# First layer of a two-layer sequence model: another order of TensorE's products, and state blocks and scan outputs moved from VectorE to ScalarE

### What does this kernel compute?

```python
k = silu(conv4(x @ W_k)); q = silu(conv4(x @ W_q)); v = silu(conv4(x @ W_v))
# per head, in chunks: att is a solved triangular matrix, u = att @ v, w = att @ kb
def step(S, xs):
    q_i, k_i, u_i, w_i = xs
    local = where(strict, 0.0, q_i @ k_i.T)
    u_adj = u_i - w_i @ S
    o_i = q_i @ S + local @ u_adj
    return S + k_i.T @ u_adj, o_i
S, o = scan(step, S0, xs)
fir_s, fir_l = conv3(v), conv31(v)
gate_in = concat([x, fir_s, fir_l, delta_out], -1)
hid = gelu(gate_in @ W_fuse1 + b_fuse1)
p = weights of the four paths from hid @ W_fuse2
o = p0 * fir_s + p1 * fir_l + p2 * delta_out + p3 * v
out = rmsnorm(o) @ W_o
```

### Which lines change?

- TensorE: the projections run in the order k, k, q, q, v, v with the two q blocks exchanged; one q projection and one v projection move to other places between the block joins; the first two hidden products move from after the scan's first step to the end of `join`; the hidden products in `main` are spread otherwise between scan steps, and the products of the scan output (6 to 8) come before those of the long convolution (4 to 6).
- VectorE: the masked copy of the state (`S`) and the scaled scan output (`d_tok`) go. The state's off-diagonal blocks are set to zero once. The taps are split 24, 19, 25 where they were 20, 25, 23, and the statistics come at the head of `main` and not at the end of `join`.
- ScalarE: copies the state's two diagonal blocks, scales the output head by head, and transposes' copies alternate with these.
- GpSimd: the power of the norms is split into k and q, three operations where there were two.
- Memory: `w_tok` moves into the `hidT` tile, and `S` has two tiles of its own.

```diff
-PROJ = (2, 3, 0, 1, 4, 5)
+PROJ = (2, 3, 1, 0, 4, 5)
-FIR_EARLY = 20
+FIR_EARLY = 24
+FIR_JOIN = 19
...
-        S = [sb("S", [P, DB, P]), w_tok[1][:].rearrange("p (a c) -> p a c", a=DB)]
+        S = [sb(f"S{j}", [P, DB, P]) for j in range(2)]
+        w_tok = [hidT[:, 0, j * D:(j + 1) * D] for j in range(2)]
...
 # VectorE
-            def scan(d, t):
-                if t < NT - 1:
-                    dve.wait_ge(s_ps, d * 3 + t + 1)
-                    nc.vector.tensor_tensor(S[t % 2][:], bank(6, 0, D).rearrange("p (a c) -> p a c", a=DB), same_head, ALU.mult).then_inc(s_ready, 1)
-                dve.wait_ge(o_ps, d * 4 + t + 1)
-                nc.vector.tensor_tensor(by_head(d_tok[:, t, :]), by_head(bank(1, 0, D)),
-                                        spread(rs[d % 2][:, t, H:2 * H], 2, DK), ALU.mult).then_inc(d_ready, 1)
...
+                if e is not None:
+                    route_stats(e)
+                if nxt is not None:
+                    norm_stats(nxt)
                 if d is not None:
-                    scan(d, 0)
-                    last(5)
+                    last(2)
                     scan_u(d, 1)
                     last(5)
-                    scan(d, 1)
-                    last(5)
                     scan_u(d, 2)
-                    last(3)
-                    scan(d, 2)
                     last(5)
                     scan_u(d, 3)
+                    last(13)
...
 # ScalarE
+            def s_out(d, t):
+                act.wait_ge(s_ps, d * 3 + t + 1)
+                for a in range(2):
+                    q = slice(64 * a, 64 * a + 64)
+                    ins = nc.scalar.activation(S[t % 2][q, :, 64 * a:64 * a + 64], ps[q, 6, 0:D].rearrange("p (a c) -> p a c", a=DB)[:, :, 64 * a:64 * a + 64], ACT.Copy)
+                ins.then_inc(s_ready, 1)
+            def d_out(d, t, e):
+                act.wait_ge(o_ps, d * 4 + t + 1)
...
+                for h in range(H):
+                    at = h * DK
+                    ins = nc.scalar.activation(d_tok[:, t, at:at + DK], bank(1, at, at + DK), ACT.Copy, scale=rs[d % 2][:, t, H + h:H + h + 1])
+                ins.then_inc(d_ready, 1)
...
+                    s_out(d, 0)
+                    d_out(d, 0, e)
+                    dT_out(d, 0)
...
 # TensorE, join
                 if b is not None:
-                    project(b, 0, e)
                     project(b, 1, e)
                 if d is not None:
                     ta_T(d, 0)
                     ta_T(d, 1)
+                if b is not None:
+                    project(b, 0, e)
...
                 if b is not None:
                     kq_T(b, 2)
                     kq_T(b, 3)
+                    project(b, 5, e)
...
+                    hidden(d, 0, 0, 2)
 # TensorE, main
+                    hidden(d, 1, 0, 2)
...
                     scan_out(d, 0)
...
                     hidden(d, 2, 0, 2)
+                    hidden(d, 3, 0, 2)
+                    scan_ws(d, 1)
                     d_T(d, 0)
...
+                    d_T(d, 3)
+                    pe.wait_ge(dT_ready, d * 4 + 4)
+                    for m in range(4):
+                        hidden(d, m, 6, 8)
...
                     pe.wait_ge(fir_step, (d + 1) * NFIR)
+                    hidden(d, 0, 4, 6).then_inc(hid_ps, 1)
```

More of the change, by code:

```diff
@@ L115, in attention0 @@
         causal = spread(const[:, C_CAUSAL:C_CAUSAL + P], 1, 2)
-        same_head = spread(const[:, C_PAIR:C_PAIR + P], 1, DB)
         mhalf = const[:, C_MHALF:C_MHALF + 32]
@@ L165, in attention0 @@
         T11 = spare[0:64].rearrange("p (n c) -> p n c", c=64)
-        w_tok = [sb(f"w_tok{j}", [P, D]) for j in range(2)]
         nwT = [sb(f"nwT{t}", [P, DB, P]) for t in range(NT)]
         uadj = sb("uadj", [P, NT, D])
-        S = [sb("S", [P, DB, P]), w_tok[1][:].rearrange("p (a c) -> p a c", a=DB)]
+        S = [sb(f"S{j}", [P, DB, P]) for j in range(2)]
         d_tok = sb("d_tok", [P, NT, D])
@@ L329, in _ @@
             nc.vector.memset(TT[:].rearrange("p n c -> p (n c)"), 0.0).then_inc(prep, 1)
+            for j in range(2):
+                nc.vector.memset(S[j][:].rearrange("p a c -> p (a c)"), 0.0).then_inc(prep, 1)
             dve.wait_ge(loaded, 16 * NLOAD)
-            dve.wait_ge(prep, 4)
+            dve.wait_ge(prep, 6)
             nc.vector.tensor_copy(w_beta[:, :, 0:H], small_w[:]).then_inc(prepared, 1)
@@ L340, in _ @@
             nc.vector.reciprocal(rtau[:], rtau[:]).then_inc(prep, 1)
-            dve.wait_ge(prep, 5)
+            dve.wait_ge(prep, 7)
             def norm_stats(b):
@@ L457, in scales @@
                 rk = rs[b % 2][:, :, 0:H]
-                dve.wait_ge(rs_ready, b * 2 + 2)
+                dve.wait_ge(rs_ready, b * 3 + 2)
                 dve.wait_ge(beta_ready, 2 * b + 2)
@@ L593, in join @@
                     kq_sums(b, 0)
+                    kq_sums(b, 1)
                     conv(b, 5)
-                    kq_sums(b, 1)
                 if e is not None:
                     o_norm(e, 0)
-                    o_sums(e, 1)
-                rest_of(3)
                 if b is not None:
                     scales(b)
+                if e is not None:
+                    o_sums(e, 1)
+                rest_of(4)
                 if e is not None:
@@ L605, in join @@
                     masked_loc(b, 0)
-                rest_of(8)
+                rest_of(6)
                 if e is not None:
                     add_out(e, 0)
-                rest_of(10)
+                if b is not None:
+                    masked_loc(b, 1)
+                rest_of(FIR_JOIN - 14)
                 if e is not None:
                     add_out(e, 1)
[L612 to L616, removed]
-            def main(b, d, e, nxt):
[L619 to L626, removed]
+            def main(b, d, e, nxt):
+                at = [FIR_EARLY + FIR_JOIN]
                 def last(n):
@@ L647, in main @@
                     norm_rows(nxt)
-                if d is not None:
-                    scan(d, 3)
                 if b == 0:
                     solve_first()
-                more(FIR_EARLY)
+                if b is not None:
+                    fir(b, 0, FIR_EARLY)
                 if e is not None:
@@ L688, in o_pow, with k_pow, q_pow @@
                 pool.tensor_tensor(ro[:, 8 * p:8 * p + 8], so[:, 8 * p:8 * p + 8], mhalf[:, 0:8], ALU.pow).then_inc(ro_ready, 1)
-            def kq_pow(b, p):
+            def k_pow(b, p):
                 pool.wait_ge(ss_ready, b * 6 + 3 * p + 3)
-                pool.tensor_tensor(rs[b % 2][:, 2 * p:2 * p + 2, :], ss[:, 16 * p:16 * p + 16].rearrange("p (t h) -> p t h", t=2),
-                                   mhalf[:, 0:16].rearrange("p (t h) -> p t h", t=2), ALU.pow).then_inc(rs_ready, 1)
+                pool.tensor_tensor(rs[b % 2][:, 2 * p:2 * p + 2, 0:H], ss[:, 16 * p:16 * p + 16].rearrange("p (t h) -> p t h", t=2)[:, :, 0:H],
+                                   mhalf[:, 0:8].rearrange("p (t h) -> p t h", t=2), ALU.pow).then_inc(rs_ready, 1)
+            def q_pow(b):
+                pool.tensor_tensor(rs[b % 2][:, :, H:2 * H], ss[:].rearrange("p (t h) -> p t h", t=NT)[:, :, H:2 * H],
+                                   mhalf[:, 0:16].rearrange("p (t h) -> p t h", t=NT), ALU.pow).then_inc(rs_ready, 1)
             def route_pow(e):
@@ L745, in join @@
                 if b is not None:
-                    kq_pow(b, 0)
-                    kq_pow(b, 1)
+                    k_pow(b, 0)
+                    k_pow(b, 1)
+                    q_pow(b)
                 if e is not None:
@@ L825, in half_out, with dT_out, uw_out @@
                                          ACT.Copy).then_inc(done, 1)
-            def uw_out(d, t):
+            def s_out(d, t):
[6 more added lines that the diff above has]
+                act.wait_ge(o_ps, d * 4 + t + 1)
+                if t == 0:
+                    act.wait_ge(rs_ready, d * 3 + 3)
+                    if e is not None:
+                        act.wait_ge(mixb_ready, e * 8 + 8)
+                for h in range(H):
+                    at = h * DK
+                    ins = nc.scalar.activation(d_tok[:, t, at:at + DK], bank(1, at, at + DK), ACT.Copy, scale=rs[d % 2][:, t, H + h:H + h + 1])
+                ins.then_inc(d_ready, 1)
+            def dT_out(d, t):
+                act.wait_ge(dT_ps, d * 4 + t + 1)
+                nc.scalar.activation(dT[:, :, t * P:(t + 1) * P], bank(7, (t % 2) * D, (t % 2 + 1) * D).rearrange("p (a c) -> p a c", a=DB),
+                                     ACT.Copy).then_inc(dT_ready, 1)
+            def uw_out(d, t, e):
                 uw = by_head(bank(6 + t % 2))
                 act.wait_ge(uw_ps, d * 4 + t + 1)
+                if t == 0 and e is not None:
+                    act.wait_ge(mix_ready, e * 8 + 8)
                 if t >= 2:
                     act.wait_ge(wT_ps, d * 4 + t - 1)
```

(67 more changed lines are left out.)

### Where does the old version spend its time?

One profiled execution on the slowest core, in us unless ns is written; L12 is line 12 of the kernel. 1 busy time (PEld: TensorE's weight loads), 2 busy tenths in 40 slices (PEclk: granted clock), 3 DMA queues, 4 the chain that ended last, 5 costly groups with the idle time before them and its releaser, 6 DMA issues. The chain is left out here.

```text
span 1887.0 us, 22830 instructions
## 1 busy us (share of the span) xinstructions
PE 1651.2 (88%) x8588; PEld 1106.1 (59%) x8588; DVE 1015.0 (54%) x2271; ACT 543.3 (29%) x1180; POOL 731.7 (39%) x883
## 2 busy tenths in 40 slices
PE   4389988897989898987449999999999999999997
PEld 2265746565666656574327666677576655666664
DVE  3788898989898998884631101111113333434431
ACT  3261616162533526131211122111212222222221
POOL 1238585766666675831032333432332111011100
PEclk9689899999999899979669999999999999999999
DMA  3110110111111111100422233331331000000000
GB/s 110 28 30 15 26 43 15 51 24 29 45 29 46 28 34 23 41 13 23 145 89 41 63 81 84 89 80 27 84 56 12 1 23 23 23 23 23 12 12 11
DMA packets 108317, 77.98 MB, mean 41 GB/s; under 512 B 57384, under 2 KB 101424, under 8 KB 108208
## 3 DMA queue, kind: packets, MB, share of 16 engines
q1 hardware_dynamic: 95920, 59.74, 11.2%
q0 software_dynamic: 12288, 16.79, 5.3%
HBM read 51.34 MB, written 25.17 MB: 41 GB/s over the span
## 5 line engine op out<-in xcount | busy, mean ns | idle before, releaser
L383 DVE SCALAR_TENSOR_TENSOR a_firT<-a_v_ch,a_fir_lw,a_firT 128x511 f32<-128x511 f32 (+14 forms) x480 | 362.6, 820 | 0.0
L1546 DVE TENSOR_SCALAR ex_ye<-ps,gT 128x256 f32<-128x256 f32 x64 | 30.9, 483 | 389.8 <-PE ps L1911 389.8
L1911 PE MATMUL ps<-ex_w,ex_mid 128*128 128x256 f32 x1024 | 224.0, 379 | 0.0
L1898 PE MATMUL ps<-ex_gx,ex_w 128*128 128x512 f32 x512 | 222.3, 594 | 0.0
L1911 PEld LDWEIGHTS ps<-ex_w,ex_mid 128*128 128x128 f32 x1024 | 193.9, 190 | 29.8 <-issue 4.3
L1731 POOL DMA_INDIRECT acc_dram<-ex_ye,idxT x64 | 100.2, 1566 | 278.6 <-DVE ex_ye L1546 278.4
L1794 ACT ACTIVATE ex_mid<-ps 128x512 f32<-128x512 f32 x128 | 76.4, 597 | 381.6 <-PE ps L1898 381.6
L1898 PEld LDWEIGHTS ps<-ex_gx,ex_w 128*128 128x128 f32 x512 | 97.4, 191 | 118.5 <-issue 118.2
L718 POOL TENSOR_TENSOR a_prod<-a_Yp,a_spare 128x126 f32<-128x126 f32 (+22 forms) x217 | 119.5, 551 | 110.0 <-DMA a_Yp<-y_dram 94.4
L1112 PE MATMUL ps<-a_firT,a_w_f 128*128 128x512 f32 x256 | 125.6, 614 | 20.3 <-DVE a_firT L383 20.3
L720 POOL TENSOR_TENSOR a_spare<-a_spare,a_prod 128x126 f32<-128x126 f32 (+22 forms) x217 | 114.4, 527 | 17.0
(11 more groups left out here) (279 smaller groups left out, 2981.0 us busy)
## 6 DMA issues: line engine op xcount, KB each, us to landing
ex_w<-in_L_ffn_w SPq DMA_DIRECT2D x16, 1024.0 KB, 8.9
a_xa<-in_L_attn_hidden_states SPq DMA_DIRECT2D x8, 512.0 KB, 4.1
a_xr<-in_L_attn_hidden_states SPq DMA_DIRECT2D x8, 512.0 KB, 4.7
a_Yp<-y_dram SPq DMA_DIRECT2D x16, 256.0 KB, 3.8
acc_dram<-a_xr SPq DMA_DIRECT2D x8, 512.0 KB, 2.9
xn_dram<-a_gxn SPq DMA_DIRECT2D x8, 512.0 KB, 3.2
l_xw<-acc_dram SPq DMA_DIRECT2D x8, 512.0 KB, 3.9
out<-l_xw SPq DMA_DIRECT2D x8, 512.0 KB, 2.9
```

The costliest lines, as they stand in the source:

```text
L383: nc.vector.scalar_tensor_tensor(out[:, kind, c, s:], v, w[:, c, n - 1 - s:n - s], out[:, kind, c, s:], ALU.mult, ALU.add).then_inc(fir_st ...
L1898: ins = mm(ps[:, up_bank(e, half, f), :], w1[j][:, c, f * P:(f + 1) * P], gx[j][:, c, half * 512:(half + 1) * 512], start=c == 0, stop=c = ...
L1911: ins = mm(dn_slot(n), mid[half][:, f, (n % 4) * CAP:(n % 4 + 1) * CAP], w2[j][:, f, :], start=f == 0, stop=f == FB - 1)
```

### How long did it take before?

| what | value |
|---|---|
| time, median of 3 runs | 1898.08 us (1897.51 to 1898.68) |
| profiled execution, own time | 1888.8 us |
| profiled execution, span | 1887.0 us |
| TensorE (PE) busy | 1651.2 us, 88% |
| VectorE (DVE) busy | 1015.0 us, 54% |
| ScalarE (ACT) busy | 543.3 us, 29% |
| GpSimd (POOL) busy | 731.7 us, 39% |
| mean granted TensorE clock | 0.94 |

### Faster or slower?

The edit saved 0.78% of the run time.

The changed kernel takes 1881.14 us (1878.15 to 1882.26, 4 runs) beside 1897.80 us for the kernel before: ratio 0.9922, 95% interval 0.9902 to 0.9942. The medians differ by 16.7 us; the ratio makes the gain 14.8 us (11 to 19 us). The time lies in the forecast's range, but the gain is only about half of the 30 us forecast.

What follows compares the result with a forecast made beforehand. VectorE and TensorE were taken to share the limit in eight scan steps; 4.5 us a step off VectorE makes 36 us, of which, with the earlier add, about 30 was expected: 1868 us, range 1842 to 1892 us.

Steps and rivals of the forecast that it cites:

- the sign: Whole kernel: faster by over 0.2% at chance 0.79, within 0.2% at 0.08, slower by over 0.2% at 0.13.
- the tap split counted as help: Scan: the residual add comes six taps earlier, which serves TensorE's 9.7 us wait for it between 250 and 600 us.
- VectorE's relief: Eight scan steps: 2.9 us of work and 1.65 us of waiting leave VectorE, 4.5 us a step, 36 us.
- The step that was left out: TensorE's products: hardly changed in number; spreading wide products among small ones may shift the clock either way, counted as nothing.
- ScalarE had room: Scan steps: ScalarE, 30 to 40% busy, takes 5 to 6 us more a step; each scaled output about 0.5 us longer.
- The rival: Scan: ScalarE's in-order queue causes two 1 us stalls a step, costing 16 us, 1914 us; chance of slower 0.13.

### Why the prediction had the sign and missed the size

**The main cause.** The change bundles three changes, and they pull against each other: a new order (of TensorE's products above all, but also of work on VectorE, ScalarE and GpSimd), the move of the scan's state copies and scaled outputs from VectorE to ScalarE, and another split of the 68 convolution taps on VectorE (early at the end of `main`, in `join`, and in the scan). In gains against the kernel before, timed beside it:

| order and places of the change | tap split early/join/scan | scan copies and outputs on | gain, us |
|---|---|---|---|
| no | 20/25/23 | ScalarE | 7.2 |
| yes | 24/19/25 (the change's) | VectorE | 5.2 |
| yes | 24/19/25 | ScalarE (the change) | 16.7 |
| yes | 20/23/25 | VectorE | 28.7 |
| yes | 20/23/25 | ScalarE | 43.2 |

The 24/19/25 split gives back most of what the new order brings: with 20 taps early and 23 in the join, and nothing else different, the kernel took 1852.17 us and not 1881.14 us. So the measured gain is about 29 us from the new order and 15 us from the move, less what the split cost, 27 to 29 us (43.2 - 16.7 by the gains, 29.0 by the times; the kernel before differed by 2.4 us between the two comparisons). That the time still fell into the forecast's range is luck: the prediction counted neither the gain of the new order nor the cost of the split, and the two nearly cancel.

**The step that failed first: the tap split counted as help.** The prediction said that the residual add comes six taps earlier and that this serves TensorE's wait for it at the scan, 9.7 us between 250 and 600 us. That wait did go. But it is gone also with 23 taps in the join, only two fewer than before, while with the move alone, in the old order, 12.4 of its 14.9 us in five steps stayed. Two taps of 0.83 us hardly end a wait of 3.0 us a step, so the earlier add was needed little or not at all. In the changed kernel it is VectorE that waits at this add (five steps):

```profile
DVE a_xr L494 <- PE ps L1127: 6.0, 14, 0.5
```

Nor did the add come six taps earlier in VectorE's whole list: 45 of a sequence's taps stood ahead of it before and 43 after, since four had only moved to the end of `main`. The taps are filler, work that nothing needs at once, and there these four stand between the normalized rows for routing and the copy of the routing scores. TensorE's beta product at the head of `join` needs that copy, because both use one PSUM bank. VectorE is already the later engine there: TensorE waited 19.5 us in five steps at the beta product (3.9 us a step). With the split put back this wait is gone, and VectorE's idle time fell from 10.6 to 6.1 us a step at nearly equal work: 1.8 us a step of the fall came at the scan's corrections, the rest mostly in the join, where taps had been taken away. TensorE's own work also fell, from 91.4 to 89.6 us a step: in four of five steps of the changed kernel the granted clock fell with the wait, and the 16 beta products behind it took 2.9 to 3.8 us, where they took 2.05 us in every step with the split put back. Making only the copy earlier, with all 24 taps kept ahead of the softmax, gained 7.5 us; moving four taps to the end of the scan gained 17.3 us; the remaining 11.7 us came only with the four taps in the join. The prediction looked at the wait that an earlier add would end and did not ask what the same taps would delay at their new place.

**The term that was mis-sized: VectorE's relief at 4.5 us a step, 36 us.** It was added up from 2.9 us of work and 1.65 us of waiting that would leave VectorE. Put into the kernel before alone, the move gained 7.2 us over eight steps, 0.9 us a step; with the new order it gained 9.1 us, and 15.3 us with the better split, 1.9 us a step at most. Two parts of the sum did not hold. The 2.9 us of work a step left VectorE's list, but its busy time fell by 1.4 us, since neighbours took longer: the taps' first products went from 0.53 to 0.65 us, the normalized rows for routing from 0.52 to 0.59 us, which is half of the difference; the other half is spread over many operations. And the 1.65 us of waiting for the scan's products did not leave with the outputs: VectorE waited for TensorE at another place. In the changed kernel it waited at the scan's corrections (the sums that finish u), 15.9 us in five steps (3.2 us a step). With the move alone it waited at the softmax for the gate's products, where the kernel before had waited 2.5 us (280 to 800 us):

```profile
DVE a_lg L397 <- PE ps L1329: 16.8, 6, 2.9
```

The Trainium skill, "Perfetto Trace Analysis", section "Optimizing Scalar/DVE Operations", says that offloading work to ScalarE may make sense where VectorE is saturated. Here the move gained 7 to 15 us although VectorE was short of saturated, idle for 11 of 103 us a step.

**The step that was left out: the new order.** The prediction counted nothing for it. With the split of 20, 23 and 25 and the scan's operations still on VectorE, the new order gained 28.7 us, about as much as the split cost and more than the move. TensorE's three longest waits, in five steps of the kernel before, were these:

```profile
PE ps L1134 <- DVE a_xr L492: 14.9, 5, 3.8
PE ps L1112 <- DVE a_firT L383: 13.3, 5, 2.8
PE ps L1069 <- ACT a_Y L805: 13.0, 5, 2.6
```

The residual add, the taps and the scaled blocks Y: none of the three is left in that run. Its five steps (the windows view; TensorE's busy time first, VectorE's third):

```profile
287.40:785.00 497.60, 450.70 (x3247) 312.16 (x3246) 464.02 (x887) 211.30 (x473) 348.92 (x488) 0.95 0.13 33
```

TensorE's idle time fell from 12.0 to 9.4 us a step and VectorE's from 11.0 to 6.7 us, at a granted clock of 0.95 as before. The order of work on VectorE, ScalarE and GpSimd and two taps of the join differ in that run too; which of the moved products, projections and statistics does most of this was not tried.

**What held.** ScalarE had room, though it was at 41% in five steps of the kernel before and not at 30 to 40%. Its scaled outputs became 0.85 us longer (1.26 us for 0.41 us), where the prediction had about 0.5 us, and cost TensorE 0.5 us a step at the transposed outputs. The rival, two stalls of TensorE of 1 us a step behind ScalarE's queue, did not come.

### What carries over to other kernels?

Where two engines are equally busy and wait for each other in turn, ask of each stretch which engine is late there. Filler work, which nothing needs at once, belongs in a stretch where its engine idles for the other, and taking it from one place is only half of the change: price the place where it goes. Count a wait as gained only if no later operation waits for the same engine, and time the parts of a bundled change one by one: here an edit of two numbers was worth 29 us, more than the whole change gained.

### What did the runs show of the hardware?

A VectorE sum of two 128x256 tiles took 0.42 us at 499.69 us in the changed kernel, with no GpSimd operation beside it; the average of such sums there was 0.701 us. It was 1.142 us in the run in which the scores' copy stood after 16 of the 24 early taps. There GpSimd was at its own additions for a convolution at the same time (the first line is of the changed kernel, the others are of that run):

```profile
499.69 0.42 DVE L438 TENSOR_TENSOR a_dT<-a_dT,a_hidT 128x256 f32<-128x256 f32 x1
...
601.23 1.09 POOL L655 TENSOR_TENSOR a_q_ch<-a_tap,a_q_ch 128x510 f32<-128x510 f32 x1 [0.17 <-POOL a_q_ch L655]
601.27 1.33 DVE L435 TENSOR_TENSOR a_dT<-a_hidT 128x256 f32<-128x256 f32 x1
602.49 1.26 POOL L655 TENSOR_TENSOR a_q_ch<-a_tap,a_q_ch 128x509 f32<-128x509 f32 x1 [0.17 <-POOL a_q_ch L655]
602.63 1.40 DVE L438 TENSOR_TENSOR a_dT<-a_dT,a_hidT 128x256 f32<-128x256 f32 x1
```

Each of these VectorE sums starts within 0.14 us of a GpSimd addition and ends 0.28 us behind it (spans on GpSimd are rough). The two sums cost (22.8 - 14.0) + (17.3 - 10.9) = 15.2 us more in five steps than in the changed kernel, about 3 us a step, beside the 3.9 us a step of waiting that the earlier scores' copy removed. The Trainium skill, "SBUF — State Buffer", section "SBUF: two separate sides", says that a VectorE operation with two inputs in SBUF and a GpSimd operation that reads SBUF lock each other out for a whole instruction; these rows agree.

A wait can cost TensorE more than its length. In one step of the changed kernel the engine idled for 3.66 us, at full clock, while it waited for the scores' copy, and behind that the granted clock was at its lower level, 1.2 GHz, for part of the next two stretches, with means of 0.76 and 0.66 of 2.4 GHz (windows of the changed kernel; the last row is of the kernel with the tap split put back):

```profile
386.00:388.40 2.40, 0.00 (x0) 0.00 (x0) 2.40 (x4) 0.03 (x1) 2.40 (x3) 1.00 0.75 120
388.40:390.50 2.10, 1.92 (x13) 1.95 (x14) 1.82 (x11) 0.59 (x3) 0.45 (x1) 0.76 0.57 197
390.50:394.00 3.50, 3.50 (x10) 2.04 (x10) 3.01 (x12) 0.18 (x1) 1.35 (x3) 0.66 0.00 0
...
487.20:490.30 3.10, 0.00 (x0) 0.00 (x0) 3.06 (x5) 1.09 (x1) 3.10 (x4) 1.00 0.49 75
490.30:494.00 3.70, 3.65 (x21) 2.72 (x22) 3.25 (x17) 0.78 (x4) 2.04 (x4) 1.00 0.79 159
...
476.00:481.00 5.00, 4.71 (x20) 2.44 (x18) 4.01 (x16) 2.08 (x7) 3.39 (x7) 1.00 0.53 93
```

In the next step the same wait, 3.18 us long, left the clock at 1.00. In the other three of five steps the clock was lower behind the wait again (means of 0.50, 0.57 and 0.66 in stretches of 3.6 to 4 us). The 16 beta products took 2.02 us in the step that kept its clock and 2.93 to 3.75 us in the four others; with the tap split put back, without the wait, they took 2.05 us in all five steps, at 1.00. The Trainium skill, "TensorE: Matmul & The Clock Gate", section "Part 1: The HAM clock gate (the "warmup" mystery)", says that the clock falls to half after idle time; the first step agrees, and the second shows that not every such wait costs it.
